# First residual through TensorE, and five probability blocks split by GpSimd, in a decoder layer

### What is the reference?

```python
# x (32, 64, 512), ctx (32, 64, 512)
# self attention: 32 query heads, 8 key/value heads of 128, 4-bit codes with a scale for each 128 rows
q, k, v = x @ dequant(q_codes), x @ dequant(k_codes), x @ dequant(v_codes)
q, k = rope(q), rope(k)
attn = softmax(q @ k.T / sqrt(128) + causal_mask)
x = layernorm(x + (attn @ v) @ dequant(o_codes))
# cross attention over the 512 channels of each sequence
scores = einsum('bcn,bcm->bnm', ctx, x) / sqrt(64)        # 512 x 512 for each sequence
attn = softmax(scores, axis=-1)
x = layernorm(x + einsum('bnm,bcm->bcn', attn, ctx))
# gated FFN, 512 -> 1376 -> 512
h = silu((x @ Wg.T) * ag) * ((x @ Wu.T) * au)
x = layernorm(x + (h @ Wd.T) * ad)
```

### What does the change do?

- The residual x is added to the output projection by TensorE: a float32 matmul of `r2` with an identity times 256 (`ident_unit`) into each accumulator, in groups 6 and 7. The layer norm reads the accumulators, with its epsilon scaled to match; VectorE's residual operation goes.
- Of the 16 probability blocks, five (2, 4, 6, 8, 10) are copied by ScalarE from PSUM to SBUF in float32, and GpSimd makes their high and low parts from the copy. The other eleven are split as before, high by ScalarE, low by VectorE.
- VectorE scales every pair in one operation; before, ScalarE scaled the odd pairs in two. The inverse sums are taken in one GpSimd operation for each pair.
- The six loads of FFN weights, issued by GpSimd, stand in three places: two ahead of the first layer norm's inverse deviations, two behind each of them.
- The order tables of the cross attention have new values.

```diff
-ONCE = {"mask": 1.56, "context": 793.36, "context_turned": 959.65, "context_low": 858.63, "context_turned_low": 902.04}
+ONCE = {"residual_0": 636.165, "residual_1": 734.445, "mask": 1.56, "context": 793.36, "context_turned": 959.65, "context_low": 858.63, "context_turned_low": 902.04}
...
-VECTOR_PAIRS = (0, 2, 4, 6)
-SCALAR_PAIRS = (1, 3, 5, 7)
+COPIED = (2, 4, 6, 8, 10)
 CROSS_AT = {
     "c_score": (0.00,),
-    "c_top": (18.89, 26.17),
-    "c_exp": (49.33, 57.02),
-    "c_turn": (36.48, 42.50),
-    "c_high": (69.94, 77.72),
-    "c_low": (57.65, 64.10),
-    "c_inverse": (298.75, 298.99),
-    "c_values": (57.98, 64.03),
-    "c_scale": (78.20,),
-    "c_scale_half": (97.02, 98.45),
-    "c_turn_back": (89.96,),
+    "c_top": (14.78, 15.40),
+    "c_exp": (4.80, 7.62),
+    "c_turn": (16.17, 19.95),
+    "c_high": (14.29, 18.71),
+    "c_low": (32.43, 37.09),
+    "c_copy": (12.37,),
+    "c_copy_high": (32.10,),
+    "c_copy_low": (37.81,),
+    "c_inverse": (39.90,),
+    "c_values": (27.87, 30.07),
+    "c_scale": (43.30,),
+    "c_turn_back": (35.40,),
 }
-CROSS_BEGIN = (0.00, 22.70, 42.52, 60.86, 78.36, 96.12, 115.03, 131.02)
+CROSS_BEGIN = (0.00, 10.11, 18.35, 26.95, 34.53, 43.86, 50.85, 59.56)
 CROSS_ONCE = {
-    "residual1": (-447.27, -104.77),
-    "stats1": (-234.29, -62.09),
-    "mean1": (-172.20, -56.18),
-    "eps1": (-126.66, 12.38),
-    "rstd1": (0.06, 82.93),
-    "x1": (-113.82, 32.10),
-    "x1_high": (-453.22, 85.90),
-    "x1_low": (-76.66, 72.68),
-    "residual2": (170.95, 273.68),
-    "stats2": (178.98, 274.01),
-    "mean2": (181.50, 283.40),
-    "eps2": (181.96, 296.20),
-    "rstd2": (471.92, 491.84),
-    "x2": (193.14,),
-    "x2_turn": (187.16,),
-    "x2_high": (218.37,),
-    "x2_low": (271.42,),
-    "table": (281.87,),
+    "stats1": (-314.53, -39.17),
+    "mean1": (-289.24, -28.62),
+    "eps1": (-116.64, -12.00),
+    "rstd1": (-98.71, 13.32),
+    "x1": (-99.59, -4.27),
+    "x1_high": (-357.15, 4.80),
+    "x1_low": (-4.98, 29.74),
+    "residual2": (76.58, 110.96),
+    "stats2": (82.23, 111.36),
+    "mean2": (83.93, 112.54),
+    "eps2": (86.89, 127.95),
+    "rstd2": (88.52, 113.65),
+    "x2": (91.65,),
+    "x2_turn": (85.25,),
+    "x2_high": (78.69,),
+    "x2_low": (102.23,),
+    "table": (79.30,),
...
-        pairs = {"c_scale": VECTOR_PAIRS, "c_scale_half": SCALAR_PAIRS}.get(name, range(PAIRS))
-        steps += [(CROSS_BEGIN[p] + at, name, p, i) for p in pairs for i, at in enumerate(CROSS_AT.get(name, ()))]
+        for p in range(PAIRS):
+            for i, at in enumerate(CROSS_AT.get(name, ())):
+                copied = 2 * p + i in COPIED
+                if name in ("c_high", "c_low") and copied or name.startswith("c_copy") and not copied:
+                    continue
+                steps.append((CROSS_BEGIN[p] + at, name, p, i))
         steps += [(at, name, j, 0) for j, at in enumerate(CROSS_ONCE.get(name, ()))]
     return [step[1:] for step in sorted(steps)]
+
+
+def copied_before(u):
+    return sum(v < u for v in COPIED)
...
+        turned = q_all[:].rearrange("p a h t -> p (a h t)").rearrange("p (a f) -> p a f", f=HID)
...
-            for n in range(len(f_in)):
-                load_ffn(n)
+            load_ffn(0)
+            load_ffn(1)
 
             def reciprocal_deviation(norm, j):
                 n = TILES * norm + j
                 nc.gpsimd.tensor_tensor(rstd[:, norm, j:j + 1], meanvar[:, norm, j, 1:2], minus_half[:],
                                         ALU.pow).then_inc(rstd_ready, 1)
 
-            for what, p, half in cross_order("rstd1", "c_inverse", "rstd2"):
+            for what, p, half in cross_order("rstd1", "c_inverse", "c_copy_high", "c_copy_low", "rstd2"):
+                u = 2 * p + half
+                n = copied_before(u)
                 if what == "c_inverse":
-                    u = 2 * p + half
-                    pool.wait_ge(c_exp, u + 1)
-                    nc.gpsimd.tensor_tensor(cinv[:, u:u + 1], csum[:, u:u + 1], minus_one[:], ALU.pow).then_inc(cinv_ready, 1)
+                    pool.wait_ge(c_exp, u + 2)
+                    nc.gpsimd.tensor_tensor(cinv[:, u:u + 2], csum[:, u:u + 2], minus_one[:].to_broadcast([P, 2]),
+                                            ALU.pow).then_inc(cinv_ready, 1)
+                elif what == "c_copy_high":
+                    pool.wait_ge(copied, n + 1)
+                    if u >= 3:
+                        pool.wait_ge(c_values, u - 2)
+                    nc.gpsimd.tensor_copy(cph[:, u % 3, :], turned[:, n % 2, :]).then_inc(copied_high, 1)
+                elif what == "c_copy_low":
+                    pool.wait_ge(copied_high, n + 1)
+                    nc.gpsimd.tensor_tensor(cpl[:, u % 3, :], turned[:, n % 2, :], cph[:, u % 3, :],
+                                            ALU.subtract).then_inc(copied_low, 1)
                 elif what == "rstd1":
                     reciprocal_deviation(0, p)
+                    load_ffn(2 * p + 2)
+                    load_ffn(2 * p + 3)
                 elif what == "rstd2":
                     reciprocal_deviation(1, p)
...
+                    nc.scalar.activation(ident_unit[:], ident[:], ACT.Copy, scale=S_UNIT)
...
-            for what, p, half in cross_order("x1_high", "c_high", "c_exp", "c_scale_half", "x2_high", "table"):
+            for what, p, half in cross_order("x1_high", "c_high", "c_copy", "c_exp", "x2_high", "table"):
...
-                elif what == "c_scale_half":
-                    j, n = place(p)
-                    act.wait_ge(c_values, 2 * p + 2)
-                    act.wait_ge(cinv_ready, u + 1)
-                    nc.scalar.activation(un[:, j, n, rows_of(half)], v_bank[:, half, :], ACT.Copy,
-                                         scale=cinv[:, u:u + 1]).then_inc(un_scalar, 1)
+                elif what == "c_copy":
+                    n = copied_before(u)
+                    act.wait_ge(c_turned, u + 1)
+                    if n >= 2:
+                        act.wait_ge(copied_low, n - 1)
+                    nc.scalar.activation(turned[:, n % 2, :], t_bank[u % 2], ACT.Copy).then_inc(copied, 1)
...
+                eps = EPS * S_UNIT ** 2 if norm == 0 else EPS
...
-            dve.wait_ge(res_in, 16)
-            for what, p, half in cross_order("residual1", "stats1", "mean1", "eps1", "x1", "x1_low", "c_top", "c_low", "c_scale",
+            for what, p, half in cross_order("stats1", "mean1", "eps1", "x1", "x1_low", "c_top", "c_low", "c_scale",
                                              "residual2", "stats2", "mean2", "eps2", "x2", "x2_low"):
                 u, j = 2 * p + half, p
-                if what == "residual1":
+                if what == "stats1":
                     dve.wait_ge(out_done, REP * (NKV - 1) + 2 * j + 2)
-                    nc.vector.scalar_tensor_tensor(r2[:, j, :], acc[j][:], 1.0 / S_UNIT, r2[:, j, :],
-                                                   ALU.mult, ALU.add).then_inc(r1_ready, 1)
-                elif what == "stats1":
-                    dve.wait_ge(r1_ready, j + 1)
-                    statistics(0, j, r2[:, j, :])
+                    statistics(0, j, acc[j][:])
                 elif what == "mean1":
                     mean_and_variance(0, j)
                 elif what == "eps1":
                     add_eps(0, j)
                 elif what == "x1":
-                    normalise(0, j, x1[:, j, :], r2[:, j, :]).then_inc(x1_ready, 1)
+                    normalise(0, j, x1[:, j, :], acc[j][:]).then_inc(x1_ready, 1)
                 elif what == "x1_low":
                     x1_low(j)
                 elif what == "c_top":
                     dve.wait_ge(c_scores, u + 1)
                     nc.vector.tensor_reduce(negmax[:, u:u + 1], c_bank[u % 4], AX.X, ALU.max, negate=True).then_inc(c_max, 1)
                 elif what == "c_low":
-                    dve.wait_ge(cph_ready, u + 1)
+                    dve.wait_ge(cph_ready, u - copied_before(u) + 1)
                     nc.vector.tensor_tensor(cpl[:, u % 3, :], t_bank[u % 2], cph[:, u % 3, :],
                                             ALU.subtract).then_inc(cpl_ready, 1)
                 elif what == "c_scale":
                     j, n = place(p)
                     dve.wait_ge(c_values, 2 * p + 2)
-                    dve.wait_ge(cinv_ready, 2 * p + 2)
+                    dve.wait_ge(cinv_ready, p + 1)
                     nc.vector.tensor_tensor(un[:, j, n, :].rearrange("p (h c) -> p h c", h=2), v_bank[:],
                                             cinv[:, 2 * p:2 * p + 2].unsqueeze(2).to_broadcast([P, 2, SEQ]),
-                                            ALU.mult).then_inc(un_vector, 1)
+                                            ALU.mult).then_inc(un_ready, 1)
...
-            for what, g, i in order("project", "scores", "turn_v", "turn_p", "values", "output"):
```

(45 more changed lines are left out.)

### Where does the old version spend its time?

The page is one execution under the profiler, slowest core; times in us unless marked ns, Lnnn a source line. Parts: engine busy times, 40 slices in busy tenths (PEclk is TensorE's granted clock), DMA queues, the critical chain, the costliest instruction groups (busy, mean ns, idle before and its releaser), DMA issues.

```text
span 216.4 us, 4558 instructions; the slowest of 8 cores (212.3 to 216.4 us)
## 1 busy us (share of the span) xinstructions
PE 184.7 (85%) x1528; PEld 126.3 (58%) x1528; DVE 170.6 (79%) x371; ACT 140.5 (65%) x376; POOL 81.2 (38%) x97
## 2 busy tenths in 40 slices
PE   7185695879999999999999979998789888999970
PEld 2053474665866756866667646543357677777840
DVE  0469969899999999999999985445999976434384
ACT  2525548869789599598696996631899965433420
POOL 8315246255273472462543543154444311000002
PEclk9859888899999999999999996999999999999997
DMA  5999999997999999999991600007999910000002
GB/s 114 172 172 167 169 168 229 148 210 182 201 156 143 211 188 164 196 240 172 216 205 23 195 0 0 0 3 122 158 147 152 206 28 0 3 0 3 0 3 97
DMA packets 8086, 26.84 MB, mean 124 GB/s; under 512 B 1184, under 2 KB 1632, under 8 KB 8064
## 3 DMA queue, kind: packets, MB, share of 16 engines
q0 software_dynamic: 3744, 14.81, 41.6%
q1 hardware_dynamic: 3696, 11.35, 22.7%
q10 hardware_dynamic: 624, 0.39, 0.9%
HBM read 40.77 MB, written 0.59 MB: 191 GB/s over the span
## 4 chain that ended last, share of the span: by engine, by line
PE 64%; ACT 10%; DVE 9%; issue 7%; POOL 4%; DMA 4%; POOLq 0%; DVEq 0%; ACTq 0%
PE ring L837 11%; PE ring L838 10%; PE ps_s L864 7%; PE acc L849 5%; PE acc L850 5%; PE acc L851 5%; DMA w<-in_w_qkv 4%; PE ps_o L893 3%; PE acc L981 2%; ACT prob L496 2%; ACT part L558 2%; PE acc L982 2%; PE ring L973 2%; PE ring L972 2%; PE ps_p L882 2%
## 5 line engine op out<-in xcount | busy, mean ns | idle before, releaser
L837 PE MATMUL ring<-xh,w 128*128 128x256 f16 x192 | 48.6, 289 | 14.3 <-issue 8.4
L633 DVE SCALAR_TENSOR_TENSOR part<-ring,sc_qkv,part 128x256 f32<-128x256 f32 x96 | 45.4, 478 | 4.5 <-ACT part L478 3.9
L838 PE MATMUL ring<-xl,w 128*128 128x256 f16 x192 | 48.5, 289 | 0.0
L478 ACT ACTIVATE part<-ring,sc_qkv 128x256 f32<-128x256 f32 x48 | 22.9, 478 | 28.1 <-PE ring L838 27.9
L837 PEld LDWEIGHTS ring<-xh,w 128*128 128x128 f16 x192 | 20.2, 105 | 27.8 <-issue 17.6
L416 POOL TENSOR_TENSOR q_rot<-q_rot,q_sw 128x512 f32<-128x512 f32 x16 | 20.7, 1294 | 41.4 <-ACT q_sw L505 29.2
L338 POOL TENSOR_TENSOR q_js<-q_all,table 128x512 f32<-128x512 f32 x16 | 20.3, 1270 | 24.1 <-DVE q_all L633 23.4
L849 PE MATMUL acc<-wo,oh 128*128 128x512 f16 x64 | 24.9, 388 | 0.1
L850 PE MATMUL acc<-wo_low,oh 128*128 128x512 f16 x64 | 24.8, 387 | 0.0
L851 PE MATMUL acc<-wo,ol 128*128 128x512 f16 x64 | 24.8, 387 | 0.0
L838 PEld LDWEIGHTS ring<-xl,w 128*128 128x128 f16 x192 | 19.8, 103 | 3.2
(11 more groups left out here) (137 smaller groups left out, 460.9 us busy)
## 6 DMA issues: line engine op xcount, KB each, us to landing
s_rows<-s_parts SPq DMA_DIRECT2D x8, 1024.0 KB, 17.6
w<-in_w_qkv POOLq DMA_DIRECT2D x6, 768.0 KB, 15.5
wo<-in_w_out POOLq DMA_DIRECT2D x8, 512.0 KB, 18.5
w<-in_w_ffn POOLq DMA_DIRECT2D x5, 768.0 KB, 17.6
w<-in_w_qkv POOLq DMA_DIRECT2D x6, 256.0 KB, 11.7
x<-in_x_t SPq DMA_DIRECT2D x2, 256.0 KB, 5.7
r<-in_x_nat SPq DMA_DIRECT2D x1, 512.0 KB, 17.9
x<-in_ctx_nat SPq DMA_DIRECT2D x1, 512.0 KB, 12.3
```

The source lines that it names most:

```text
L478: nc.scalar.activation(part[:, n % 3, 0, :], ring[2 * n % RING][:, 0:TOK], ACT.Copy, scale=sc_qkv[:, g, i, 0:1]).then_inc(act_scaled, 1)
L633: nc.vector.scalar_tensor_tensor(out, ring[(2 * n + c // 2) % RING][:, c % 2 * TOK:(c % 2 + 1) * TOK], sc_qkv[:, g, block_i, c:c + 1], par ...
L837: nc.tensor.matmul(out, lhs, xh[:, c, :], start=True, stop=False)
L838: m = nc.tensor.matmul(out, lhs, xl[:, c, :], start=False, stop=True)
```

### How long did it take before?

| | |
|---|---|
| median of 3 runs | 217.53 us (216.77 to 218.11) |
| the profiled execution | 218.21 us; span of its slowest core 216.4 us |
| spans of the eight cores | 212.3 to 216.4 us |
| granted TensorE clock of the cores | 0.954 to 0.977 |
| busy: PE, DVE, ACT, POOL | 85%, 79%, 65%, 38% |
| last output projection matmul issued | 147.19 us |
| first cross-attention score matmul | 150.24 us |
| first maximum (L736) | 151.74 us |
| last low part (L739) begins | 175.90 us |
| table load for the FFN's function (L569) | 177.83 us, 1.28 us long |

### What was predicted before the run?

The prediction took VectorE and ScalarE, 3.71 and 3.98 us busy of 4, as both full in the cross attention. Hand-over -1.0, cross attention -2.2, table -0.4 and residual matmuls +0.8 gave -2.8 us, to 214.7 us, range 212.3 to 217.3.

### Faster or slower?

New time over old: 0.9905, so faster.

| | before | after |
|---|---|---|
| median of 12 runs | 218.01 us (216.77 to 220.36) | 215.73 us (215.03 to 217.22) |
| ratio | | 0.9905, 95% interval 0.9883 to 0.9927 |
| spans of the eight cores, profiled | 212.3 to 216.4 us | 210.3 to 213.9 us |
| the profiled execution | 218.21 us | 215.74 us |

A forecast was written before the change was run, and what follows sets the result against it.

The forecast's parts named there:

- Hand-over: Output projection to cross attention: spread loads and no residual operation ready x1 2 us earlier; idle matmuls limit gain to 1.0 us.
- the dropped residual operation: Hand-over: VectorE's residual operation of 0.69 us goes, counted with the moved loads toward x1 ready 2 us earlier.
- Cross attention: Cross attention, about 150 to 177 us: VectorE and ScalarE, both full, shrink alike, so 2.2 us less.
- ScalarE's share: Cross attention: ScalarE loses eight scalings of 0.31 us, 2.0 to 2.5 us less; its five copies cost what high parts did.
- both full engines shrink alike: Cross attention: VectorE loses 2.2 us, ScalarE 2.0 to 2.5 us, so 2.2 us was counted as gain.
- Table load: A function table loaded earlier, counted as 0.4 us gained.
- Price of the residual on TensorE: Projections: two float32 matmuls of 512 columns, 0.85 us each, 1.7 us in all, half taken as hidden: +0.8 us.
- The rival: Cross attention: in-order TensorE waits 0.8 us or more for each of five GpSimd blocks, matmuls unhidden: 219 us; slower 0.11.

### Why was the prediction right in its total and partly wrong in its terms?

The prediction was -2.8 us, to 214.7, with a range from 212.3 to 217.3; the kernel took 215.73, 2.1 us less than before (ratio 0.9905). Direction and range held. Terms used below: the hand-over is the way from the last output projection matmul to the first maximum of the cross attention; the cross attention is taken from the first exponential to the last low part on VectorE; the idle matmuls are nine on a tile of zeros that TensorE issues behind the last output matmul. The main cause of the gain is two shortenings behind the last output matmul, 2.5 us together (another 0.2 came on the way into the FFN). The cross attention became 1.4 us shorter: GpSimd makes five of the 16 low parts (with none through GpSimd, in the same order, it took 25.11 us instead of 21.93). The hand-over became 1.1 us shorter: four of six weight loads left GpSimd's queue ahead of the first inverse deviation. About 1.2 us are paid back in the projections. At equal clock that leaves 1.5 us, about half of the forecast; that the total came nearer is in part luck, as the end of this section says.

- Hand-over, forecast -1.0, measured -1.10 (first score 3.05 to 2.25 us behind the last output matmul, first maximum 1.50 to 1.20 behind that). The step held, and so did its limit, the idle matmuls. But I had credited the dropped residual operation as well, and it gave almost nothing: in the kernel before, with only the loads spread, the hand-over was already 1.04 us shorter, since the 0.7 us of VectorE was hidden by the same idle matmuls. Reading PSUM also made each x1 0.81 us instead of 0.55. The Trainium skill, "VectorE: DVE Perf Modes", section "Mode 2×_2P — use both read ports for one tensor", says that an operation with one tensor source can read float32 through two ports from SBUF, but not from PSUM, which has one; the two durations agree.
- Cross attention, forecast -2.2, measured -1.40. This is the step that was mis-sized. The 2.2 us taken off VectorE met the measured 2.11, but partly by luck: five dropped low parts gave 2.8 us, not 3.45, since such operations start 0.6 us apart though each lasts 0.69; three more scalings in the stretch took 1.16 back, and 0.55 came from x1 of the second tile, which had only moved ahead of the stretch. ScalarE's share was overstated (1.24 us less, against 2.0 to 2.5); six of its eight scalings had lain in this stretch. What failed is "both full engines shrink alike, so the stretch shrinks by as much": VectorE was idle for 1.16 us of the stretch before and 1.86 after. TensorE, busy 20.2 of 22.0 us, now ends more of VectorE's waits (0.7 us of the longer ones, against 0.2 before): with 64 of the 192 matmuls of probabilities by values left out (1.9 us) the changed kernel's stretch fell by 0.71 us and these waits were gone, while the kernel before's fell by 0.37. TensorE isn't the bound by itself either, or the 1.9 us would have come back; the three engines are within some 2 us of each other.
- Table load, forecast -0.4. The stretch from the last low part to the first low part of the FFN became 0.19 us shorter, and not by the table. The table was loaded 1.12 us earlier and the first FFN activation came 0.70 us sooner, but the FFN's first low part stands on VectorE behind the second tile's residual and norm, and from that residual operation to it took 3.35 us in both kernels. What got shorter is the way from the last low part to that residual, 2.33 to 2.13 us.
- Price of the residual on TensorE, forecast +0.8 for 1.71 us of matmuls, half of them hidden. Without the matmuls the stretch to the last output matmul, at full clock, took 103.76 us against 104.73: 0.97. The size was nearly right, its ground was not: the half was read from TensorE's 2.56 us of 4 at 126 to 130 us, which holds its wait ahead of the last group's scores. The two matmuls stand at 106 and 121 us, and TensorE of the kernel before was busy 3.98 of 4 us at 106 to 110 and 4.00 of 4 at 118 to 122. Another 0.24 us of delay there stays with the matmuls gone; a scaling on ScalarE that starts 0.28 us late in the last group's projections goes with it, and its cause is open. Together +1.21.
- The rival, TensorE waiting in order for the blocks through GpSimd and the gain eaten (219 us), did not come. GpSimd needs 0.61 and 1.16 us for a block, 1.8 where 2.1 was assumed, and among TensorE's listed waits in the cross attention none is for GpSimd.

These terms give -1.5 us at equal clock, and the median span over all cores and executions fell by 1.5 to 1.9. A likely source of the rest is seen in the profiles but was not tried by itself. Ahead of the last group's scores TensorE waits some 1.5 us for the rotated keys, and behind that wait some cores run at half clock for 3.4 us, as on the slowest core of the kernel before (granted clock 0.50; columns: stretch, length, busy us of PE, PEld, DVE, ACT and POOL with their instructions, granted clock, DMA share, GB/s):

```profile
131.60:135.00 3.40, 3.40 (x13) 1.75 (x12) 1.38 (x3) 1.68 (x12) 1.80 (x1) 0.50 0.00 0
```

This lengthened the stretch from those scores to the last output matmul from 16.2 to 17.1 us. Five of eight cores did so in the profile before and two after; by the median of all eight cores the projections are then only 0.35 us longer instead of 1.21, and the terms add up to -2.3. In the profiles of five kernels with the residual matmuls 7 of 40 cores did so, in those of five kernels without them 23 of 40. So the residual matmuls, which stand in front of that wait, may earn a part of their price. The prediction had no such term.

What the move of the residual is worth by itself stays open. With it undone, in the changed kernel's order, the ratio to the kernel before was 0.9971 instead of 0.9905. There the first maximum came 2.30 us behind the first score instead of 1.20, and in the one profile five of eight cores then lost the clock; whether they do in other executions was not looked at. In the old order, with the loads spread, the residual on VectorE left the hand-over within 0.06 us of the changed kernel's.

### What carries over to other kernels?

Look what an engine has to issue ahead of a small operation that others wait for: in the kernel before, six DMA issues of 0.55 us on GpSimd stood ahead of a 0.6 us inverse deviation, and moving four of them shortened the way to the first maximum by 1.0 us (ratio 0.9939, 0.9903 to 0.9975) by itself. When work is taken off two full engines, look at the third, here TensorE at 20.1 of 23.4 us: it held them at single points, and of 2.1 us less work on VectorE 1.4 came back as time. Before crediting an operation that disappears, see whether something else that the next step waits for, here nine idle matmuls, ends as late without it. And take the spare time of an engine from the place where the new work will stand: 2.56 of 4 us busy at 126 us said nothing of 106 and 121 us.

### What did the hardware show that I had not expected?

A delay can cost more than its length, through TensorE's clock. With all six loads ahead of the inverse deviation in the changed kernel, TensorE was busy 2.6 of the 6 us behind its idle matmuls, with no single idle gap over 1.1 us; then all eight cores ran at 1.2 instead of 2.4 GHz for 3.4 us or more, and the cross attention took 23.36 us instead of 21.93. In the changed kernel (4.3 us of the 6 busy) and in the kernel before (3.8) no core lost the clock there. With six idle matmuls more and all loads ahead, three cores kept the clock and took 21.92 us; five lost it and took up to 23.29, though in the 3.5 us behind the idle matmuls, before any of them fell, TensorE was busy 1.93 us on all eight. So the work of this stretch does not settle by itself which core loses the clock. The Trainium skill, "TensorE: Matmul & The Clock Gate", section "What's actually happening", says that the clock is gated by how busy TensorE has recently been. The run with all loads ahead agrees, with gaps that are each short; why three of eight cores kept the clock in the other run is not shown.

A GpSimd conversion of 512 float32 elements to float16 took 0.61 us, and the subtraction with two sources 1.16 us, nearly twice as long.
